# One group in TensorE's loop, U and the inverse in one tile each, and the skipped program in loops

## Chip, cores, metric

One core of a Trainium2 chip. The metric is the device time of one execution of the whole program, in microseconds (us). Engines in this text: PE (TensorE), PEld (its weight loads), DVE (VectorE), ACT (ScalarE), POOL (GpSimd), SP (SyncE, which here only issues DMAs).

## What is computed

A decoder layer with norms behind its three parts. Batch 4, 1024 tokens, width 256; only the first part, a gated recurrence of inner width 512, is touched by the change.

```python
xi, z = split(x @ Win.T)                      # 512 each
log_lam = -8 * softplus(omega) * sigmoid(xi @ Wl.T + bl); lam = exp(log_lam)
v = xi @ Wv.T + bv
h = xi[:, 0]
for t in 1..1023:                             # a Householder reflection, then a decay
    Qh = h - 2 * v[t] * (v[t] . h) / (v[t] . v[t])
    h  = lam[t] * Qh + (1 - lam[t]) * xi[t]
x = layernorm(x + (silu(z) * h_all) @ Wout.T)
x = layernorm(x + align(ctx, x))              # DTW alignment of the context to x
x = layernorm(x + real(ifft(fft(x) @ w)) + bias)
```

## The kernel before

The program is five blocks, one after the other, each closed by a barrier of all engines: the recurrence, a general recurrence that is run only when a flag is set (with these inputs it isn't, and each engine jumps over its own program of it), projection and distances, alignment, output.

The recurrence goes over time in NG = 8 groups of GT = 128 steps, each of NCH = 4 chunks of L = 32 steps. The 512 channels are CT = 4 tiles of 128 partitions, the batch lies beside them (CB = 16). Within a chunk the reflections are solved together: prefix sums S of the gates give the factors exp(slope * S) and its inverse; U is V times the first, K is V times the second, KB's other half is X (the input term, made by `make_b`) times the inverse. `gram` multiplies U by KB into a 32x32 matrix for each chunk and batch (128 small matmul and as many weight loads), whose unit triangular inverse T is made in four levels that go back and forth between PE (`level_y`, `level_t`), ACT (`evac_y`) and DVE (`level`). The inverse is stored in Sd. Then the chain, which is sequential over chunks: `chain_q` (U times the last h), `chain_start` on DVE (E's first column, then qs), `chain_p` (qs times Sd), `chain_end` on DVE (two products and a scan that gives H, L625, L629, L631), and `gate`, which multiplies H into the output.

The engines run the same software pipeline, `group_loop`: `body(-1)`, a loop of three turns with two bodies each (g = 0 to 5, with the parity of g as a Python number, so that tiles with two buffers are addressed statically), `body(6)`, `body(7)`. Body g does four things: the chain of group g; V's last tile and X of group g+1 with the makes (U, K, B, KB and `make_a`), its gram and levels; and the projections l (the gates), z and most of V for group g+2. On PE the projections are a stream of 32 steps (two LDWEIGHTS and two MATMUL each, L176) that fills the gaps of the chain at the places `P0_AT`, `Q_AT`, `GRAM_AT`, `LEVEL_AT`: V's last tile and the first X behind `chain_p` 0, half of the last X behind `chain_p` 2.

On DVE the order of a body is: `chain_end` 0; then for n = 1, 2, 3: one half of the make, `chain_start` n, the other half, `chain_end` n, where the make is U for n = 1, K for n = 2, B for n = 3; then `make_kb`, `make_a`, `t_start` and four times `prefix`, `gate`, `level`. `make_u` waits for V of all tiles and for `s_gex` (ACT's `grow`, which wrote exp(slope S) into U's own tile); `make_k` waits for `s_ginv`, the four exponentials that ACT makes in place of S; `make_b` waits for ACT's copies of X of all tiles (`ev["x"]`) and for `s_lam`.

On ACT the order is: V's last tile (L369), the four exponentials of S (L420), the four of lam (L423), the four copies of X (L426), a wait for H of the group's last chunk, l (L364), z (L359), `evac_y` between them, `grow` (L393) and V.

U has two tiles (one lies in the space of the token tiles, `x_all` in the profile), and Sd has two. `carry()` (L206) is a weight load and a matmul of one bf16 column on a tile of zeros that stands behind a wait at each level.

Of the kernel before, what the change touches and what calls it, by code (L numbers as in the profile page):

```python
# [12 lines left out]
P = 128  # L13
# [35 lines left out]
def recurrence_block(nc, dram, HG, X1, ahead, cst):  # L49
# [8 lines left out]
    with ExitStack() as ctx:  # L58
# [22 lines left out]
        U = [homes[3].rearrange("p (s l) -> p s l", s=SEG), sb("U1", [P, SEG, L])]  # L81
# [12 lines left out]
        Sd = [sb(f"Sd{i}", [P, NCH, B, L]) for i in range(2)]  # L94
# [15 lines left out]
        ld = {k: sem("ld_" + k) for k in ("in", "w", "small", "x0", "x1")}  # L110
# [18 lines left out]
        def _(sp_):  # L129
            def load_x(g, par):  # L130
                for k in range(KD):
                    sp_.dma_start(xT[:, par, k], dram["x_t"][k][:, :, bass.ds(g * GT, GT)]).then_inc(ld[f"x{par}"], 16)
# [36 lines left out]
        def _(te):  # L169
            def multiply(kind, par, c, k):  # L170
# [5 lines left out]
                return te.matmul(PJ[c][:, :], lhs, xT[:, par, k, :, :], start=(k == 0), stop=(k == KD - 1))  # L176

            def project(kind, G, par, c, k0=0, k1=KD):
                if k0 == 0:
# [4 lines left out]
                    if not (start and kind == "z"):  # L184
                        te.wait_ge(ev[before[kind][0]], CT * (G - before[kind][1]) + c + 1)
                    if kind == ("z" if start else "l") and c == 0:
                        te.wait_ge(ld[f"x{par}"], (G - par + 2) * (8 * KD))
# [5 lines left out]
            def gram(G, par):  # L193
                te.wait_ge(s_kb, 3 * (G + 1))
                te.wait_ge(s_u, 2 * (G + 1))
                for n in range(NCH):
                    for c in range(CT):
                        for b in range(B):
                            s = (n * CT + c) * B + b
                            last = te.matmul(GR[L * b:L * b + L, 2 * L * n:2 * L * (n + 1)], U[par][:, s, :],  # L200
# [26 lines left out]
            def chain_q(g, par, n):  # L227
                te.wait_ge(s_h, NCH * g + n + 1)
                h0 = H[n - 1]
                for c in range(CT):  # L230
                    for b in range(B):
                        last = te.matmul(CQ[L * b:L * b + L, 0:1], U[par][:, (n * CT + c) * B + b, :],
                                         h0[:, c * B + b, L:L1], start=(c == 0), stop=(c == CT - 1))
                last.then_inc(pe_q, 1)

            def chain_p(g, par, n):
# [3 lines left out]
                te.matmul(CP[:, 0:P], qs[:, 0:1].broadcast_to([P, P]), Sd[par][:, n, :, :],  # L240
# [36 lines left out]
            te.wait_ge(s_const, 10)  # L277
# [67 lines left out]
            group_loop(te, body, count_outside)  # L345

        @block.scalar
        def _(act):
# [33 lines left out]
            act.wait_ge(s_const, 10)  # L382
# [15 lines left out]
            grow(0, 0)  # L398
# [13 lines left out]
            def body(g, par, chain, do_vx, do_zl):  # L412
# [46 lines left out]
                if do_zl:  # L459
                    if chain:  # L460
                        act.wait_ge(pe_q, NCH * (g + 1))
                    grow(g + 2, par)
# [6 lines left out]
        def _(dve):  # L469
            consts = [(lam[0], 0.0), (lam[1], 0.0), (S, 0.0), (keep, 1.0), (E, 0.0), (Sd[0], 0.0), (Sd[1], 0.0), (idle, 0.0)]  # L470
# [5 lines left out]
            dve.wait_ge(s_const, 10)  # L476
# [50 lines left out]
            def make_u(G, par, i):  # L527
# [4 lines left out]
                dve.wait_ge(s_gex, CT * (G + 1))  # L532
                dve.tensor_tensor(U[par][:, half(i), :], U[par][:, half(i), :], V[par][:, half(i), :], ALU.mult).then_inc(s_u, 1)

            def make_k(G, par, i):
# [10 lines left out]
            def make_b(G, par, i):  # L546
                dve.wait_ge(ev["x"], CT * (G + 1))
# [4 lines left out]
                dve.scalar_tensor_tensor(X[par][:, half(i), :], lam[par][:, half(i), 1:L1], 1.0, X[par][:, half(i), :],  # L552
                                         ALU.subtract, ALU.mult).then_inc(s_nb, 1)

            def make_kb(G, par):
                dve.wait_ge(s_nb, 2 * (G + 1))
# [36 lines left out]
            def level(G, par, lv):  # L593
# [10 lines left out]
                else:  # L604
                    for b in range(B):
                        q = slice(L * b, L * b + L)
                        dve.transpose(Sd[par][q, :, b, :], Tm[q, :, :]).then_inc(s_t, 1)
# [54 lines left out]
            def body(g, par, do_chain, do_vx, do_zl):  # L662
                nxt = 1 - par
                makes = (make_u, make_k, make_b)
# [4 lines left out]
                for n in range(1, NCH):  # L669
                    if do_vx:  # L670
                        makes[n - 1](g + 1, nxt, 0)
# [4 lines left out]
                    if do_vx:  # L676
                        makes[n - 1](g + 1, nxt, 1)
# [54 lines left out]
def general_recurrence_block(nc, dram, HG, X1, ahead, cst):  # L732
# [3 lines left out]
    with ExitStack() as ctx:  # L736
# [3 lines left out]
        def sem(name):  # L740
# [18 lines left out]
        tm = sb("g_tm", [P, 12])  # L759
        s = {k: sem("g_" + k) for k in ("w", "x", "wc", "wce", "init", "pj", "sig", "ev", "lam", "evz", "fix", "nb",  # L760
                                        "pr", "sum", "step", "done", "again", "out", "mom", "dev", "inv", "norm")}
# [35 lines left out]
        def _(te):  # L797
            def program():
# [10 lines left out]
                def body(g, first):  # L809
                    te.wait_ge(s["x"], (g + 1) * (16 * KD))  # L810
                    if not first:
                        te.wait_ge(s["done"], g)
# [19 lines left out]
                groups(te, body)  # L832
                te.wait_ge(s["done"], NG)
                te.wait_ge(s["again"], 16 * EARLY_TILES)
# [9 lines left out]
        def _(act):  # L844
            def program():
# [22 lines left out]
                groups(act, body)  # L868
                for n in range(EARLY_TILES):
                    act.wait_ge(s["mom"], 2 * n + 2)  # L870
# [1104 lines left out]
```

## Time and profile before

| | us |
|---|---|
| median of 3 runs | 709.8 |
| lowest, highest | 707.68, 717.93 |
| the profiled execution, its time | 708.78 |
| its span | 706.7 |
| recurrence, from its first matmul to ACT's last instruction | 7.6 to 397.0 |

The rows come from that one execution. Times are microseconds from the span's start. A row of the timeline gives start, duration, engine, line, operation, what is written and read, how many instructions are merged in it, and in brackets how long the engine was idle before it and what released it ("issue": nothing that the profile shows; "PEq": PE's sequencer). MATMUL rows merged over several instructions give the stretch they cover. f32 matmuls appear as two MATMUL and two LDWEIGHTS each.

### The profile page before, as it was taken

What the parts mean: (1) busy time and instruction counts of PE and PEld (TensorE: products, weight loads), DVE (VectorE), ACT (ScalarE), POOL (GpSimd) and SP (SyncE); (2) the same over time, 40 slices, a digit from 0 to 9 for tenths busy, and PEclk for the clock granted to TensorE, in tenths of its full rate; (3) what the DMA queues carried; (4) which work ended last, traced back from release to release, by engine and by line L of the source; (5) the groups of instructions that cost most, each with busy time, mean ns of one, the idle gap of its engine ahead of it and who ended that gap; (6) DMA issues with size and microseconds to landing.
All of it is one profiled execution on the core that took longest, in us unless ns stands there. A gap on an engine that the chain in (4) does not pass through costs nothing. (4 is left out here: it accounts for less than half of the span.)

```text
span 706.7 us, 23844 instructions
## 1 busy us (share of the span) xinstructions
PE 581.9 (82%) x10043; PEld 355.9 (50%) x10048; DVE 567.0 (80%) x1781; ACT 342.6 (48%) x768; POOL 14.4 (2%) x26
## 2 busy tenths in 40 slices
PE   5899999998899989999878299898778544657996
PEld 2344444443444444444466177676676332545884
DVE  4047797997979888898988579866989888886995
ACT  1376554645445563654511154454124241756897
POOL 0000000000000000000000140000001000000000
PEclk9999999999999999999999699998558555556999
DMA  9001010100101002000100250002000000000113
GB/s 307 2 1 31 2 31 4 31 3 3 31 3 31 3 3 67 2 31 4 61 3 1 62 139 3 2 3 68 15 5 1 1 2 4 3 4 1 59 62 120
DMA packets 22480, 21.34 MB, mean 30 GB/s; under 512 B 1066, under 2 KB 20837, under 8 KB 22373
## 3 DMA queue, kind: packets, MB, share of 16 engines
q1 hardware_dynamic: 22373, 19.77, 9.1%
q8 instruction: 84, 1.38, 0.8%
q14 instruction: 23, 0.19, 0.1%
HBM read 15.58 MB, written 4.19 MB: 28 GB/s over the span
## 5 line engine op out<-in xcount | busy, mean ns | idle before, releaser
L176 PE MATMUL bank<-x_all 128*128 128x512 f32 x512 | 252.8, 619 | 15.7 <-DMA x_all<-in_x_t 7.6
L176 PEld LDWEIGHTS bank<-x_all 128*128 128x128 f32 x512 | 88.9, 192 | 93.3 <-issue 77.8
L1112 PE MATMUL b_bank<-wout,HG 128*128 128x256 f32 x176 | 45.5, 403 | 13.1 <-PEq L736 12.5
L1112 PEld LDWEIGHTS b_bank<-wout,HG 128*128 128x128 f32 x176 | 33.0, 198 | 19.3 <-issue 12.6
L521 DVE TENSOR_TENSOR_SCAN S<-keep,lam 128x528 f32<-128x528 f32 x32 | 39.9, 1255 | 2.0 <-DVE St L590 1.2
L631 DVE TENSOR_TENSOR_SCAN H<-lam,E 128x528 f32<-128x528 f32 x32 | 40.2, 1258 | 1.1
L1486 PE MATMUL c_bank<-unit,Zd 32*32 32x32 bf16 x616 | 20.8, 193 | 23.6 <-DVE Zd L1717 19.6
L1439 PE MATMUL c_bank<-tri,Zd 32*32 32x32 f32 x1472 | 29.5, 253 | 10.7 <-issue 9.0
L364 ACT ACTIVATE lam<-bank,bias 128x512 f32<-128x512 f32 x32 | 20.1, 693 | 36.8 <-DVE H L631 32.6
L1717 DVE TENSOR_TENSOR_SCAN Zd<-F,Zd 128x65 bf16<-128x65 bf16 x93 | 32.8, 353 | 4.4 <-ACT F L1582 0.8
L1677 DVE TENSOR_TENSOR_SCAN HG<-HG 128x65 f32<-128x65 f32 x92 | 32.6, 354 | 4.5 <-ACT HG L1593 1.1
L359 ACT ACTIVATE HG<-bank 128x512 f32 (+1 forms) x32 | 18.7, 594 | 33.2 <-PE bank L176 33.2
L1439 PEld LDWEIGHTS c_bank<-tri,Zd 32*32 32x32 f32 x1472 | 28.1, 175 | 12.8 <-issue 12.8
L1796 PE MATMUL d_bank<-Mf,x2T 128*128 128x256 f32 x128 | 32.8, 378 | 0.0
L206 PEld LDWEIGHTS bank<-idle 128*32 128x32 bf16 x64 | 5.9, 92 | 50.2 <-ACT Ym L374 23.3
L369 ACT ACTIVATE V<-bank,bias 128x512 f32<-128x512 f32 x32 | 20.8, 677 | 20.0 <-PE bank L176 20.0
L1181 ACT ACTIVATE sd<-mv,eps 128x1 f32<-128x1 f32 x22 | 6.5, 294 | 47.1 <-DVE mv L1252 47.1
L1486 PEld LDWEIGHTS c_bank<-unit,Zd 32*32 32x32 bf16 x616 | 13.3, 98 | 31.6 <-DVE Zd L1717 24.3
L1145 PE MATMUL b_bank<-ctxT,x1T 128*32 128x77 f32 x1024 | 23.1, 232 | 6.6 <-DVE Zd L1283 6.6
L388 ACT ACT_TABLE_LOAD x22 | 28.2, 1283 | 0.4
L374 ACT ACTIVATE Ym<-bank 128x128 f32<-128x128 f32 x32 | 8.9, 277 | 36.5 <-PE bank L215 36.4
L597 DVE TENSOR_TENSOR gm<-bank,tri 128x128 f32<-128x128 f32 x32 | 9.3, 292 | 19.6 <-PE bank L224 19.6
(253 smaller groups left out, 1248.2 us busy)
## 6 DMA issues: line engine op xcount, KB each, us to landing
x_all<-in_x_t SPq DMA_DIRECT2D x16, 256.0 KB, 3.0
x_all<-in_x_tok SPq DMA_DIRECT2D x8, 512.0 KB, 5.4
out_y<-x_all SPq DMA_DIRECT2D x8, 512.0 KB, 2.9
HG<-in_wlv_t SPq DMA_DIRECT2D x1, 2048.0 KB, 11.1
x_all<-in_win_t SPq DMA_DIRECT2D x1, 1024.0 KB, 4.9
ctxT<-in_ctx_t SPq DMA_DIRECT2D x1, 616.0 KB, 5.4
HG<-in_win SPq DMA_DIRECT2D x1, 512.0 KB, 6.3
wout<-in_wout_t SPq DMA_DIRECT2D x1, 512.0 KB, 7.4
```

What stands on the lines that cost most here:

```text
L176: return te.matmul(PJ[c][:, :], lhs, xT[:, par, k, :, :], start=(k == 0), stop=(k == KD - 1))
L369: act.activation(seg(V[par], c), bank_view(c), ACT.Identity, bias=bias[:, 1, c:c + 1]).then_inc(ev["v"], 1)
L388: act.activation(tab[:, i:i + 1], cst["eps"][:, 0:1], function)
L521: dve.tensor_tensor_scan(flat(S, n), keep[:, :, :].rearrange("p s l -> p (s l)"), flat(lam[par], n), 0.0, ALU.mult, ALU.add).then_inc(s_sc ...
L631: dve.tensor_tensor_scan(h1[:, :, :].rearrange("p s l -> p (s l)"), flat(lam[par], n), E[:, :, :].rearrange("p s l -> p (s l)"), 0.0, ALU. ...
L1112: last = te.matmul(PO[n % 2][:, 0:D], token_tile(HG[:, c], i), wout[:, c, :], start=(c == 0), stop=(c == CT - 1))
L1145: last = te.matmul(PD[jb % 2][L * b:L * b + L, HR * h:HR * h + HR], own, half_rows(ctxT[:, k, b, :], h), start=(k == 0), stop=(k == KD - 1))
L1439: last = te.matmul(turned[i % 2][q, at:at + CW], src, cst["tri"][q, 0, :], start=True, stop=True)
L1486: te.matmul(out, E[q, k, m], plus, start=True, stop=False)
L1677: dve.tensor_tensor_scan(R[:, k + 1, 1:RW], M[:, k % RING, :], Dk[:, k, :], R[:, k + 1, 0:1], ALU.min, ALU.add).then_inc(s_row, 1)
L1717: dve.tensor_tensor_scan(S[:, k, 1:TW], F[:, k, 0:LC + 1], E[:, k, 0:LC + 1], S[:, k, 0:1], ALU.add, ALU.mult).then_inc(s_path, 1)
L1796: last = te.matmul(PF[j % 4][:, 0:D], x2T[:, j % 4, k, :], Mf[:, k, :], start=False, stop=(k == KD - 1))
```

## The change

In the recurrence:

- PE's loop holds one body instead of two. It is a loop of three turns around one of two turns, whose counter is the parity, and xT is addressed with it at run time. The other engines keep their loop of two bodies.
- U is one tile. `grow` writes the exponentials into a new tile Ex, and `make_u` writes U = Ex * V by chunks (quarters), each behind the `chain_q` of the group before that reads the same chunk.
- `make_b` works in quarters as well, and the order of the makes around the chain is new: K's first half ahead of `chain_start` 1, U's first two quarters behind it; K's second half ahead of 2, a U quarter and a B quarter behind it; two B quarters ahead of 3, a U quarter and a B quarter behind it.
- Sd is one tile.
- PE issues `carry()` behind the wait ahead of V's last tile and of the first l.
- The loads of x count on one semaphore; in the loop they wait for the first l of the group before instead of its predecessor's last x.

In the general recurrence, which is jumped over: PE's groups are one loop (the first is no longer written apart), and its ten output tiles are a loop of one body, for which ACT copies each tile's operands to fixed places (hb, xb).

```diff
-        U = [homes[3].rearrange("p (s l) -> p s l", s=SEG), sb("U1", [P, SEG, L])]
+        U = homes[3].rearrange("p (s l) -> p s l", s=SEG)
+        Ex = sb("Ex", [P, SEG, L])
...
-        Sd = [sb(f"Sd{i}", [P, NCH, B, L]) for i in range(2)]
+        Sd = sb("Sd", [P, NCH, B, L])
...
+            sp_.wait_ge(ld["x"], 16 * KD)
             load_x(1, 1)
...
-                    sp_.wait_ge(pe["x"], (pair * 2 + (par - 1)) * CT)
+                    sp_.wait_ge(pe["l"], (pair * 2 + (par - 1)) * CT + 1)
                     load_x(pair * 2 + par, par)
...
-                return te.matmul(PJ[c][:, :], lhs, xT[:, par, k, :, :], start=(k == 0), stop=(k == KD - 1))
+                return te.matmul(PJ[c][:, :], lhs, xT[:, at(par), k].rearrange("p o b t -> p (o b) t"), start=(k == 0), stop=(k == KD - 1))
...
+                    if not isinstance(par, int) and (kind, c) in (("v", CT - 1), ("l", 0)):
+                        carry()
...
-            group_loop(te, body, count_outside)
+            body(-1, 1, False, True, True)
+            with te.Fori(0, NG // 2 - 1) as pair:
+                with te.Fori(0, 2) as par:
+                    body(pair * 2 + par, par, True, True, True)
+            body(NG - 2, 0, True, True, False)
+            count_outside()
+            body(NG - 1, 1, True, False, False)
...
-            def grow(G, par):
+            def grow(G):
                 act.wait_ge(s_scan, NCH * (G + 1))
+                if not (isinstance(G, int) and G == 0):
+                    act.wait_ge(s_u, NCH * G)
                 for c in range(CT):
-                    act.activation(seg(U[par], c), seg(S, c)[:, :, :, 0:L], ACT.Exp,
+                    act.activation(seg(Ex, c), seg(S, c)[:, :, :, 0:L], ACT.Exp,
                                    scale=slope[:, 0, c:c + 1]).then_inc(s_gex, 1)
...
-            def make_u(G, par, i):
+            def make_u(G, par, n):
+
+                own = slice(n * CB, (n + 1) * CB)
+                dve.wait_ge(s_gex, CT * (G + 1))
+                if not (isinstance(G, int) and G == 0):
+                    dve.wait_ge(pe_q, NCH * (G - 1) + n + 1)
+                dve.tensor_tensor(U[:, own, :], Ex[:, own, :], V[par][:, own, :], ALU.mult).then_inc(s_u, 1)
+
+            def make_k(G, par, i):
                 dve.wait_ge(ev["v"], CT * (G + 1))
...
             def make_b(G, par, i):
+
+                own = slice(i * CB, (i + 1) * CB)
                 dve.wait_ge(ev["x"], CT * (G + 1))
...
-                makes = (make_u, make_k, make_b)
+
+                def makes(n, after):
+
+                    if n == 1 and not after:
+                        make_k(g + 1, nxt, 0)
+                    if n == 1 and after:
+                        make_u(g + 1, nxt, 0)
+                        make_u(g + 1, nxt, 1)
+                    if n == 2 and not after:
+                        make_k(g + 1, nxt, 1)
+                    if n == 2 and after:
+                        make_u(g + 1, nxt, 2)
+                        make_b(g + 1, nxt, 0)
+                    if n == 3 and not after:
+                        make_b(g + 1, nxt, 1)
+                        make_b(g + 1, nxt, 2)
+                    if n == 3 and after:
+                        make_u(g + 1, nxt, 3)
+                        make_b(g + 1, nxt, 3)
...
                 for n in range(1, NCH):
                     if do_vx:
-                        makes[n - 1](g + 1, nxt, 0)
+                        makes(n, False)
...
                         chain_start(g, par, n)
                     if do_vx:
-                        makes[n - 1](g + 1, nxt, 1)
+                        makes(n, True)
...
-                def body(g, first):
+                with te.Fori(0, NG) as g:
                     te.wait_ge(s["x"], (g + 1) * (16 * KD))
...
-                for n in range(EARLY_TILES):
-                    if n >= 1:
-                        te.wait_ge(s["norm"], n)
+                with te.Fori(0, EARLY_TILES) as n:
+                    te.wait_ge(s["norm"], n + 1)
+                    te.wait_ge(s["copy"], n * 2 + 2)
                     for c in range(CT):
-                        te.matmul(bank[4][:, 0:D], token_tile(HG[:, c], n), ahead["wout"][:, c, :], start=(c == 0), stop=False)
-                    te.matmul(bank[4][:, 0:D], cst["eye"][:, :], X1[:, n, :], start=False, stop=True).then_inc(s["out"], 1)
+                        te.matmul(bank[4][:, 0:D], hb[:, c, :], ahead["wout"][:, c, :], start=(c == 0), stop=False)
+                    te.matmul(bank[4][:, 0:D], cst["eye"][:, :], xb[:, :], start=False, stop=True).then_inc(s["out"], 1)
```

## Rows read from the trace of the kernel before

**Rows 1.** The page: busy time and share of the span.
```profile
PE 581.9 (82%) x10043; PEld 355.9 (50%) x10048; DVE 567.0 (80%) x1781; ACT 342.6 (48%) x768; POOL 14.4 (2%) x26
```

**Rows 2.** Window of body 1: length, busy of PE, PEld, DVE, ACT, POOL, clock, DMA.
```profile
125.30:168.00 42.70, 39.04 (x592) 18.35 (x593) 37.77 (x62) 23.27 (x40) 0.00 (x0) 1.00 0.05 14
```

**Rows 3.** Timeline of PE in body 1 up to gram.
```profile
125.30 0.49 PE L240 MATMUL bank<-Sd,qs 128*128 128x128 f32 x2 [0.17 <-DVE Sd L607]
...
130.48 0.43 PE L240 MATMUL bank<-Sd,qs 128*128 128x128 f32 x2
...
134.17 0.43 PE L232 MATMUL bank<-H,U 128*32 128x1 f32 x32 [0.69 <-DVE H L631]
...
139.41 0.43 PE L232 MATMUL bank<-H,U 128*32 128x1 f32 x32
...
145.25 1.98 PE L176 MATMUL bank<-x_all 128*128 128x512 f32 x4 [0.63 <-ACT lam L364]
147.16 1.99 PE L200 MATMUL bank<-KB,x_all 128*32 128x64 f32 x128
```

**Rows 4.** Timeline of DVE in body 1.
```profile
128.90 1.20 DVE L533 TENSOR_TENSOR x_all<-x_all,V 128x1024 f32<-128x1024 f32 x1
...
130.09 0.27 DVE L616 TENSOR_SCALAR qs<-bank,negc,w 128x1 f32<-128x1 f32 x1
130.28 1.22 DVE L533 TENSOR_TENSOR x_all<-x_all,V 128x1024 f32<-128x1024 f32 x1
131.41 0.68 DVE L625 TENSOR_TENSOR E<-V,bank 128x512 f32<-128x512 f32 x1
...
135.42 1.22 DVE L539 TENSOR_TENSOR KB<-V,S 128x1024 f32<-128x1024 f32 x1
...
137.99 1.26 DVE L631 TENSOR_TENSOR_SCAN H<-lam,E 128x528 f32<-128x528 f32 x1
```

**Rows 5.** Timeline of ACT in body 1.
```profile
127.54 0.69 ACT L369 ACTIVATE V<-bank,bias 128x512 f32<-128x512 f32 x1 [1.42 <-PE bank L176]
128.13 2.63 ACT L420 ACTIVATE S<-S,slope 128x528 f32<-128x528 f32 x4
...
136.94 0.60 ACT L426 ACTIVATE X<-bank 128x512 f32<-128x512 f32 x1 [2.25 <-PE bank L176]
...
144.50 2.44 ACT L364 ACTIVATE lam<-bank,bias 128x512 f32<-128x512 f32 x4 [5.44 <-DVE H L631]
```

**Rows 6.** The line of `carry()`: shortest, median and longest in ns.
```profile
L206 PEld LDWEIGHTS bank<-idle x64: 92/92/93, 70.2 to 372.2; 128*32 128x32 bf16 x64
```

**Rows 7.** Timeline, body 0: exponentials of S, first make.
```profile
86.90 2.63 ACT L420 ACTIVATE S<-S,slope 128x528 f32<-128x528 f32 x4
...
87.22 1.20 DVE L533 TENSOR_TENSOR U<-U,V 128x1024 f32<-128x1024 f32 x1
```

**Rows 8.** Timeline of PE: heads of bodies 2 and 4.
```profile
168.00 0.48 PE L240 MATMUL bank<-Sd,qs 128*128 128x128 f32 x2 [2.21 <-issue]
...
253.39 0.48 PE L240 MATMUL bank<-Sd,qs 128*128 128x128 f32 x2 [1.73 <-issue]
```

**Rows 9.** Windows behind those two heads, columns as in rows 2.
```profile
170.00:172.00 2.00, 2.00 (x3) 0.67 (x2) 1.23 (x1) 0.56 (x1) 0.00 (x0) 0.50 0.00 0
...
253.00:257.00 4.00, 3.61 (x10) 1.66 (x10) 3.02 (x4) 1.37 (x3) 0.00 (x0) 1.00 0.01 4
```

**Rows 10.** Timeline of PE in body 2 around gram.
```profile
191.13 1.99 PE L200 MATMUL bank<-KB,U 128*32 128x64 f32 x128
...
194.38 0.30 PE L232 MATMUL bank<-H,U 128*32 128x1 f32 x14 [1.11 <-issue]
```

**Rows 11.** DMA queues from 84 to 125 us: packets, MB, share of 16 engines.
```profile
q8 instruction: 5, 0.08, 0.8%
```

**Rows 12.** Timeline of SP and PE at the flagged seam.
```profile
397.39 8.76 SPq L46 DMA_DIRECT2D x_all<-in_x_tok  x5
...
403.37 3.75 PE L1112 MATMUL b_bank<-wout,HG 128*128 128x256 f32 x8 [12.46 <-PEq L736]
```

More of the change, by code:

```diff
@@ L108, in recurrence_block @@
         win_x = HGf[:, 2 * CT * DI:2 * CT * DI + CT * D].rearrange("p (i d) -> p i d", i=CT)
-        ld = {k: sem("ld_" + k) for k in ("in", "w", "small", "x0", "x1")}
+        ld = {k: sem("ld_" + k) for k in ("in", "w", "small", "x")}
         s_const, s_wc, s_wce, s_slope = sem("s_const"), sem("s_wc"), sem("s_wce"), sem("s_slope")
@@ L199, in gram @@
                             s = (n * CT + c) * B + b
-                            last = te.matmul(GR[L * b:L * b + L, 2 * L * n:2 * L * (n + 1)], U[par][:, s, :],
+                            last = te.matmul(GR[L * b:L * b + L, 2 * L * n:2 * L * (n + 1)], U[:, s, :],
                                              KB[:, s, :, :], start=(c == 0), stop=(c == CT - 1))
@@ L231, in chain_q @@
                     for b in range(B):
-                        last = te.matmul(CQ[L * b:L * b + L, 0:1], U[par][:, (n * CT + c) * B + b, :],
+                        last = te.matmul(CQ[L * b:L * b + L, 0:1], U[:, (n * CT + c) * B + b, :],
                                          h0[:, c * B + b, L:L1], start=(c == 0), stop=(c == CT - 1))
@@ L239, in chain_p @@
                 te.wait_ge(s_qs, NCH * g + n + 1)
-                te.matmul(CP[:, 0:P], qs[:, 0:1].broadcast_to([P, P]), Sd[par][:, n, :, :],
+                te.matmul(CP[:, 0:P], qs[:, 0:1].broadcast_to([P, P]), Sd[:, n, :, :],
                           start=True, stop=True).then_inc(pe_p, 1)
@@ L459, in body @@
                 if do_zl:
-                    if chain:
-                        act.wait_ge(pe_q, NCH * (g + 1))
-                    grow(g + 2, par)
+                    grow(g + 2)
                     for c in range(1, CT - 1):
@@ L469, in _ @@
         def _(dve):
-            consts = [(lam[0], 0.0), (lam[1], 0.0), (S, 0.0), (keep, 1.0), (E, 0.0), (Sd[0], 0.0), (Sd[1], 0.0), (idle, 0.0)]
+            consts = [(lam[0], 0.0), (lam[1], 0.0), (S, 0.0), (keep, 1.0), (E, 0.0), (Sd, 0.0), (idle, 0.0)]
             for i, (t, val) in enumerate(consts):
@@ L551, in make_b @@
                 dve.wait_ge(s_lam, CT * (G + 1))
-                dve.scalar_tensor_tensor(X[par][:, half(i), :], lam[par][:, half(i), 1:L1], 1.0, X[par][:, half(i), :],
+                dve.scalar_tensor_tensor(X[par][:, own, :], lam[par][:, own, 1:L1], 1.0, X[par][:, own, :],
                                          ALU.subtract, ALU.mult).then_inc(s_nb, 1)
             def make_kb(G, par):
-                dve.wait_ge(s_nb, 2 * (G + 1))
+                dve.wait_ge(s_nb, NCH * (G + 1))
                 dve.tensor_tensor(KB[:, :, 1, :], X[par][:, :, :], S[:, :, 1:L1], ALU.mult).then_inc(s_kb, 1)
@@ L759, in general_recurrence_block @@
         tm = sb("g_tm", [P, 12])
+        hb = sb("g_hb", [P, CT, P])
+        xb = sb("g_xb", [P, D])
         s = {k: sem("g_" + k) for k in ("w", "x", "wc", "wce", "init", "pj", "sig", "ev", "lam", "evz", "fix", "nb",
-                                        "pr", "sum", "step", "done", "again", "out", "mom", "dev", "inv", "norm")}
+                                        "pr", "sum", "step", "done", "again", "copy", "out", "mom", "dev", "inv", "norm")}
         SOPS = 8
@@ L807, in program @@
                 te.wait_ge(s["init"], 2)
-                def body(g, first):
+                with te.Fori(0, NG) as g:
                     te.wait_ge(s["x"], (g + 1) * (16 * KD))
-                    if not first:
-                        te.wait_ge(s["done"], g)
+                    te.wait_ge(s["done"], g + 1)
                     for n in range(4 * CT):
@@ L868, in program @@
                 groups(act, body)
+                act.activation(tm[:, 11:12], cst["eps"][:, 0:1], ACT.Copy).then_inc(s["norm"], 1)
+                act.wait_ge(s["done"], NG + 1)
+                act.wait_ge(s["again"], 16 * EARLY_TILES)
                 for n in range(EARLY_TILES):
+                    if n >= 1:
+                        act.wait_ge(s["out"], n)
+                    act.activation(hb[:, :, :], HG[:, :, n % B, n // B * P:(n // B + 1) * P], ACT.Copy).then_inc(s["copy"], 1)
+                    act.activation(xb[:, :], X1[:, n, :], ACT.Copy).then_inc(s["copy"], 1)
                     act.wait_ge(s["mom"], 2 * n + 2)
@@ L882, in program @@
                 dve.wait_ge(s["init"], 2)
+                dve.memset(co[:, :], 0.0).then_inc(s["done"], 1)
+                dve.wait_ge(s["done"], 1)
                 def body(g, first):
```

31 lines of the change are left out of this document (13 added, 18 removed).

## Prediction

> **What bounds the kernel now.** I read the page first: PE is busy 82% of the span and DVE 80% [rows 1], so neither share decides. The change touches only the recurrence loop (about 64 to 391 us) and the seam behind it, so I cut that stretch into windows of one body each. In body 1, from 125.30, PE is busy 39.04 of 42.70 us and DVE 37.77 [rows 2]. Both are nearly full, so the timelines of PE, DVE and ACT have to show who waits for whom.
>
> PE in body 1 [rows 3]: `chain_p` 0 at 125.30, `chain_p` 1 at 130.48, `chain_q` 2 at 134.17 (0.69 idle for H of chunk 1), `chain_q` 3 at 139.41, z of group 3 at 145.25 (0.63 idle for ACT), gram at 147.16. From `chain_p` 0 to gram is 21.86 us. On DVE [rows 4] a chunk takes 5.14 us without a gap (130.28 to 135.42): one half of U, KB or X, E and qs, the other half, then the three instructions that give H. ACT [rows 5] starts z's way free: its first copy into lam, at 144.50, has waited 5.44 us for H of the last chunk, and PE's z waits for that copy. So from 128.90 to 145.25 the path is DVE's chain, and whatever delays DVE there delays gram one for one. From gram to the next body PE is the path, 18.8 us (147.16 to the next head at 168.00, less the 2.04 of a jump, below); DVE's levels answer inside it.
>
> **The change, part by part.**
> *First K half moved up.* Before, DVE's first make (128.90) is a half of U, for which exponentials and V were ready. After, it is the first half of K, which needs all four of ACT's exponentials of S. ACT starts these at 128.13, when V of the last c (127.54, 0.69 long) is out, and takes 2.63 us: ready at 130.76 [rows 5]. So K starts about 130.80, not 128.90: DVE waits 1.90. Queued behind it on DVE are E's copy and qs of chunk 1, for which `chain_p` 1 waits on PE, with only about 0.1 us to spare (qs 130.09 + 0.27 = 130.36 against 130.48). Nothing covers the wait. PE will idle about 1.9 us before `chain_p` 1.
> *First B quarter moved up.* After, a quarter of X is made behind qs of chunk 2; before, in chunk 3. It waits for ACT's copies of X of all c. The last one follows qs 2, `chain_p` 2 and a matmul: it starts at 136.94 and ends at 137.54, with qs 2 out at 135.50 (the instruction behind it starts at 135.42) [rows 4, 5]. The distance to qs 2 is fixed, since that matmul stands behind `chain_p` 2. U's quarter fills 0.60 of it, so DVE waits 137.65 (0.1 for the signal) - 135.42 - 0.60 = 1.6. The rest of chunk 2 is behind it; `chain_q` 3 had 0.2 us to spare (H of chunk 2 at 139.25), so PE idles about 1.5 before it.
> *Same work in more pieces.* Six halves become two halves and eight quarters. A half takes 1.20, and its successor starts 1.13 behind (130.28 to 131.41); a 128x512 instruction lasts 0.68 [rows 4], so about 0.60 behind. 2 x 1.13 + 8 x 0.60 - 6 x 1.13 = 0.28 a body.
> *carry()*, twice a body: an instruction pair each whose weight load takes 92 ns [rows 6]; the one ahead of V is on the path to K, 0.1, the one ahead of l lies under DVE's chain.
> Sum for body 1: 1.90 + 1.6 + 0.28 + 0.1 = 3.9. Bodies that open without a gate (0, and 2 and 4, where it falls into the jump's stop) reach the first make earlier: in body 0 it starts at 87.22 and the exponentials end at 86.90 + 2.63 = 89.53, a wait of 2.3 [rows 7], so 4.3 there. Body 6 has no jump at its head and the same makes: as body 1. Four bodies at 3.9, three at 4.3: **28.5 us**. The opening body(-1) has no chain; its longer makes end before PE is ready for gram: nothing. Bounds: from below both waits hidden, 7 x 0.28 = 2; from above 4.6 a body, 32.
>
> *PE's loop jumps.* Before, the loop turns back twice (heads of bodies 2 and 4). There PE stands 2.21 and 1.73 us with releaser "issue"; the head of body 1, reached without a jump, waits 0.17 [rows 3, 8]. So a jump costs 2.04 and 1.56, mean 1.8. After, PE turns back at the heads of bodies 1 to 5: three jumps more, **5.4 us**, behind which the whole body is queued (V, the exponentials, K). After the 2.21 us stop the granted clock was 0.50 from 170 to 172 us (1.2 GHz), and 1.00 in the 4 us around the 1.73 us one's end [rows 9]: one fall in two jumps. With it the body's way to gram is 23.13 us (168.00 to 191.13 [rows 8, 10]) against 21.86 in body 1: 1.3 longer. In the new order only the part that makes V late counts, four of the eight slow matmuls; I take 1.0. Three jumps more at one in two: **1.5 us**, bounds 0 and 5.
>
> *Instruction blocks.* Behind gram of the loop's first half, in `chain_q` 0, PE stops on "issue" once more, 1.11 at 194.38 [rows 10] (1.11 is the longest of three like it, I take 0.97 for the mean): 2.9 us in the three bodies. Gram and `chain_q` issue 320 instructions in 2.3 us, and the instruction queue that I take for PE's brings 5 packets of 16 KB, 80 KB, in a body [rows 11], for the 592 matmuls and 593 loads of a body [rows 2] and its waits; where a block ends inside gram, its successor is late. Four of the seven grams aren't hit, so it depends on where the code lies. After, one body serves all six groups: no stop (-2.9) or six (+3.0). I take 0.
> *U's quarters, one Sd, loads.* The U quarters come behind the `chain_q` that frees them (that wait is already `chain_start`'s), so nothing. Loads of x are triggered by the first l instead of the last x, two instructions of PE later, and are wanted a body later: nothing; without that cover it would be that 1 us a body. Only such loads stand behind them on SP. One memset less on DVE lies under the loads at the start.
> *General path.* It isn't run, only jumped over. From SP's first issue behind the barrier (397.39) to PE's restart at 403.37 is 6 us [rows 12], with the flag's load, the jump and a barrier in it. PE's skipped program has 130 matmuls before and 53 after (16, then 32 a group written once instead of twice, then 5 a tile written once instead of ten times), each of four instructions as every f32 matmul here (two loads, two matmuls): some 550 and some 230 with the waits. ACT's program grows by 20. I take -1; bounds -3 (PE's jump was the last and is gone) and +0.5.
>
> Sum: 28.5 + 5.4 + 1.5 + 0 - 1 = 34.4 on the profiled execution's 708.8 (span 706.7 and 2.1 around it), 743.2. The median of the runs, 709.8, is 1.0 above that execution, inside what runs differ; I say **743**, +4.7%.
>
> A rule weighed against this: the Trainium skill, Runtime: NRT & Kernel Launch, "Instruction fetch mechanics", says instructions stream in 16 KiB blocks and a taken branch whose target is outside a two-block window waits for a fetch. By that rule all five jumps pay, as in the sum. The same section gives PE 128 KiB of instruction memory; if that kept a loop, one body would fit, which is the first rival beside its size.
>
> **Rivals.**
> *The shorter loop stays resident in PE's instruction memory.* A body fetches 80 KB now [rows 11], a turn of two bodies 160; one body might be kept where two aren't. Against: nothing in the trace shows a kept block. Then no jump and no block costs: 743.2 - 5.4 - 1.5, less the old 3.6 of jumps, 1.3 of clock and 2.9 of blocks: 728.5. Chance 0.21.
> *The new idle times throttle PE.* Each body gets stops of 1.9 and 1.5 us more. For: 2.21 us was followed by a fall. Against: 1.73 was not. If one a body leads to a fall, 7 x 1.3 more: 752.3. Chance 0.13.
> *The moved makes don't wait.* One mechanism on the other side: ACT's exponentials of S are out before DVE asks, and so the chain stays as it is. It decides at 128.90: they'd have to end 1.9 us earlier. Against: ACT takes the last V at 127.54 and is not idle behind it. Then 708.8 + 2 + 5.4 + 1.5 - 1 = 716.7, within 2%. Chance 0.09.
> *Short code pays everywhere:* no waits, a resident loop (3.6 + 1.3 + 2.9 = 7.8 less) and a seam 3 shorter: 708.8 + 2 - 7.8 - 3 = 700.0, still within 2%. Chance 0.02.
> The forecast has 0.54, own range 736 to 750 (blocks 3 either way, clock 1.5 down and 3.5 up, makes 4 up at most). 0.01 is left for what none of these names.
>
> **The numbers.** About 2% is what a measurement of this kernel can tell from no change: 724 and up is slower. Forecast, resident and throttled all lie there: 0.54 + 0.21 + 0.13 = 0.88, less 0.03 for a resident case under 724 (makes at less than their sum): 0.85. Within: 0.09 + 0.02 + 0.03 = 0.14. Faster 0.01. The range 725 to 756 holds the forecast's own, the resident case and the throttled one, and leaves out the last two and the tails.
>
> **What would show it.** On DVE, in each loop body, about 1.9 us or more idle before the first K half with ACT's exponential of S as releaser, and 1.6 before the first X quarter with ACT's copy of X; PE idle about 1.9 before `chain_p` 1 and 1.5 before `chain_q` 3; bodies of 44.5 us (21.9 + 3.9 to gram, 18.8 from there) plus a jump. "Issue" of 1.6 to 2 us at the heads of bodies 1 to 5; if those are under 0.3 and the packets of PE's instruction queue vanish in the loop, the loop is resident. A granted clock under 1 in every body would show throttling. It would be wrong if DVE's chunks stay at 5.14 us.

## The result and the profile after

| | before | after |
|---|---|---|
| median | 712.83 us (6 runs) | 731.09 us (6 runs) |
| lowest to highest | 707.68 to 721.74 | 728.74 to 733.43 |
| span of the profiled execution | 706.7 | 729.1 |

The ratio is 1.0255, 95% interval 1.0214 to 1.0296: slower, by less than the +4.7% that were forecast. The profiled execution's own difference, 22.4 us, can be followed in the trace. It is larger than the 18.3 us between the medians, since the profiled execution of the kernel before was a quick one, 4.1 under its median.

First the windows of bodies 0 to 6 of the changed kernel (length, busy time of PE, PEld, DVE, ACT, POOL, granted clock, DMA); [rows 2] is the one of body 1 before.

```profile
84.54:130.50 45.96, 40.24 (x594) 18.59 (x595) 36.85 (x64) 22.67 (x39) 0.00 (x0) 1.00 0.05 13
130.50:175.36 44.86, 40.12 (x595) 18.52 (x595) 37.55 (x65) 22.69 (x39) 0.00 (x0) 1.00 0.04 12
175.36:221.00 45.64, 41.59 (x594) 19.41 (x595) 37.63 (x65) 22.66 (x39) 0.00 (x0) 0.96 0.04 11
...
310.80:355.57 44.77, 40.13 (x594) 18.51 (x594) 37.55 (x65) 22.60 (x39) 0.00 (x0) 1.00 0.03 12
355.57:401.76 46.19, 36.61 (x615) 24.94 (x615) 37.23 (x80) 13.79 (x27) 0.00 (x0) 0.93 0.08 25
```

An undisturbed body takes 44.86 us. Before it was 42.70 less the jump's 2.04 at its end, 40.66. DVE's busy time is as before (37.55 against 37.77): the 4.2 us are waits. The timeline of DVE in body 1 shows them, the counterpart of [rows 4]:

```profile
132.85 1.26 DVE L651 TENSOR_TENSOR_SCAN H<-lam,E 128x528 f32<-128x528 f32 x1
136.34 1.22 DVE L557 TENSOR_TENSOR KB<-V,S 128x1024 f32<-128x1024 f32 x1 [2.24 <-ACT S L436]
137.48 0.17 DVE L634 COPY E<-H 128x16 f32<-128x16 f32 x1
137.57 0.27 DVE L636 TENSOR_SCALAR qs<-bank,negc,w 128x1 f32<-128x1 f32 x1
...
142.96 0.68 DVE L547 TENSOR_TENSOR x_all<-Ex,V 128x512 f32<-128x512 f32 x1
145.11 0.69 DVE L572 SCALAR_TENSOR_TENSOR X<-lam,X 128x512 f32<-128x512 f32 x1 [1.47 <-ACT X L442]
```

K's first half has waited 2.24 us for ACT's exponentials of S, with qs of chunk 1 behind it, and the B quarter 1.47 for ACT's copy of X. ACT's side of it, the counterpart of [rows 5]:

```profile
133.63 2.62 ACT L436 ACTIVATE S<-S,slope 128x528 f32<-128x528 f32 x4
...
144.48 0.60 ACT L442 ACTIVATE X<-bank 128x512 f32<-128x512 f32 x1 [2.89 <-PE bank L182]
...
153.80 2.44 ACT L378 ACTIVATE lam<-bank,bias 128x512 f32<-128x512 f32 x4 [7.21 <-DVE H L651]
```

The list of waits, cut to the bodies with a chain (84 to 400 us), adds them up: total, times, longest.

```profile
ACT lam L378 <- DVE H L651: 43.3, 6, 7.2
...
DVE KB L557 <- ACT S L436: 14.8, 7, 2.7
...
DVE X L572 <- ACT X L442: 10.7, 7, 1.8
```

25.5 us in seven bodies. On PE the same appears as idle time before `chain_p` 1 and `chain_q` 3, and at the heads something is missing; this is PE's timeline of body 1 and its successor's head, against [rows 3] and [rows 8]:

```profile
130.50 0.48 PE L248 MATMUL bank<-Sd,qs 128*128 128x128 f32 x2 [0.26 <-DVE Sd L627]
131.02 3.70 PE L182 MATMUL bank<-x_all 128*128 x8
...
137.89 0.49 PE L248 MATMUL bank<-Sd,qs 128*128 128x128 f32 x2 [1.75 <-DVE qs L636]
...
148.47 0.43 PE L240 MATMUL bank<-H,x_all 128*32 128x1 f32 x32 [1.15 <-DVE H L651]
...
156.47 1.99 PE L208 MATMUL bank<-KB,x_all 128*32 128x64 f32 x128
...
175.36 0.48 PE L248 MATMUL bank<-Sd,qs 128*128 128x128 f32 x2 [0.26 <-DVE Sd L627]
```

PE's loop has turned back ahead of 130.50 and ahead of 175.36, and in front of each `chain_p` 0 there is 0.26 us, for Sd, and no "issue". The DMA queues tell why. First the packets of the instruction queue before the change, in the whole trace and in the window 125.3 to 335.4 us, which is the loop behind its first body:

```profile
q8 instruction: 84, 1.38, 0.8%
...
q8 instruction: 27, 0.44, 0.9%
```

And now, in the whole trace and in the window 84.5 to 130.5 us:

```profile
q8 instruction: 57, 0.93, 0.5%
...
q8 instruction: 5, 0.08, 0.7%
```

In the window 130.5 to 355 us, the other five turns, there is no row of that queue at all, where the old loop had 27 packets. Of the loops only PE's is another, so in this stretch the queue is PE's. The body that was fetched in the first turn stayed. The stop behind gram (1.11 in [rows 10]) is there once, in the first turn (0.89 at 113.57), and not again.

At the flagged seam, SP's first issue behind the barrier and PE's restart, against [rows 12]:

```profile
422.21 4.53 SPq L46 DMA_DIRECT2D x_all<-in_x_tok  x5
424.07 3.06 PEld L1156 LDWEIGHTS b_bank<-wout,HG 128*128 128x128 f32 x8 [8.53 <-issue]
424.10 3.75 PE L1156 MATMUL b_bank<-wout,HG 128*128 128x256 f32 x8 [8.37 <-PEq L774]
```

1.9 us instead of 6.0. The sum over the trace, from gram to gram: the first gram comes 0.5 later (65.20 against 64.73); from it to the eighth 317.3 us instead of 292.1, +25.1; from there to PE's restart 41.6 instead of 46.5, -4.9 (4.1 of it the seam); the rest 305.0 instead of 303.3, +1.7. Together 22.4.

### The profile page after: what moved, and what is told of

The parts are those of the page before. It is cut to its first block and busy times, and to the rows that moved or that the text cites. A ratio compares the mean times of both kernels' runs of the same rounds, so it can differ in the third digit from the quotient of the medians.

```text
span 729.1 us, 24002 instructions
## 1 busy us (share of the span) xinstructions
PE 591.0 (81%) x10055; PEld 358.8 (49%) x10060; DVE 571.6 (78%) x1812; ACT 344.4 (47%) x768; POOL 13.4 (2%) x26
## 5 line engine op out<-in xcount | busy, mean ns | idle before, releaser
L182 PE MATMUL bank<-x_all 128*128 (+1 forms) x512 | 254.7, 621 | 16.6 <-DMA x_all<-in_x_t 8.2
L1530 PE MATMUL c_bank<-unit,Zd 32*32 32x32 bf16 x616 | 20.8, 193 | 23.3 <-DVE Zd L1761 19.3
L214 PEld LDWEIGHTS bank<-idle 128*32 128x32 bf16 x76 | 7.0, 92 | 54.7 <-ACT Ym L388 23.3
L557 DVE TENSOR_TENSOR KB<-V,S 128x1024 f32<-128x1024 f32 x16 | 19.4, 1214 | 17.2 <-ACT S L436 17.2
L442 ACT ACTIVATE X<-bank 128x512 f32<-128x512 f32 x32 | 18.6, 593 | 29.5 <-PE bank L182 29.2
L248 PE MATMUL bank<-Sd,qs 128*128 128x128 f32 x64 | 16.0, 334 | 16.7 <-DVE qs L636 15.0
L572 DVE SCALAR_TENSOR_TENSOR X<-lam,X 128x512 f32<-128x512 f32 x32 | 21.1, 682 | 10.7 <-ACT X L442 10.7
L248 PEld LDWEIGHTS bank<-Sd,qs 128*128 128x128 f32 x64 | 9.9, 194 | 38.3 <-DVE qs L636 30.6
```

The lines of the kernel that those rows point to most:

```text
L182: return te.matmul(PJ[c][:, :], lhs, xT[:, at(par), k].rearrange("p o b t -> p (o b) t"), start=(k == 0), stop=(k == KD - 1))
L248: te.matmul(CP[:, 0:P], qs[:, 0:1].broadcast_to([P, P]), Sd[:, n, :, :], start=True, stop=True).then_inc(pe_p, 1)
L572: dve.scalar_tensor_tensor(X[par][:, own, :], lam[par][:, own, 1:L1], 1.0, X[par][:, own, :], ALU.subtract, ALU.mult).then_inc(s_nb, 1)
L1530: te.matmul(out, E[q, k, m], plus, start=True, stop=False)
```

## The experiments

All are edits of the changed kernel.

**Both waits taken out by another order of the makes.**

```diff
-  n=1: K0 | U0 U1     n=2: K1 | U2 B0        n=3: B1 B2 | U3 B3
+  n=1: U0 | U1        n=2: K0 | U2 K1        n=3: B0 B1 | U3 B2 B3
```

(left of the bar is ahead of `chain_start` n; K in halves, U and B in quarters; `make_u`, now the first, takes over the wait for V)

> The changed kernel with its makes in another order around the chain, so that neither the first K half nor a B quarter stands where its operand is late: one U quarter ahead of qs of chunk 1 and one behind it; K's first half ahead of qs 2, a U quarter and K's second half behind it; two B quarters ahead of qs 3, the last U quarter and two B quarters behind it. Same instructions, same loop on PE. Theory (the two waits of the makes, 14.8 us and 10.7 us in the seven bodies of the changed kernel's trace, are the loss): 25 us less than the changed kernel's 731, so 704 to 708, below the kernel before, since the shorter loop's gains of some 8 us stay. Rival 1 (PE's run-time address of xT and the two extra carry() are most of the loss, and the DVE waits only follow PE): 722 to 730. Rival 2 (it is DVE's smaller pieces): 722 to 730, and DVE's chunks stay over 6 us.

Measured: 712.35 us (12 runs), ratio to the kernel before 1.0011, interval 0.9982 to 1.0040. Against the changed kernel that is 1.0255 - 1.0011 = 2.4%, 17 us. From the first gram to the eighth the trace has 294.0 us instead of 317.3: 23.3 less. The two waits are the loss; both rivals, which left 722 to 730, fall. But it isn't the 704 to 708 expected. Two things beside the loop are in the way. The start: the first gram comes at 67.08 instead of 65.20, and the granted clock fell in the opening (0.91 in the window 34 to 52 us, 1.00 in the changed kernel's). The end: from the eighth gram to the restart it is 43.9 instead of 41.6. The granted clock fell once more there, 0.56 from 368 to 370 us and 0.59 from 370 to 372, and four matmuls of an output tile took 2.07 us where they otherwise take 1.13; the changed kernel has 1.00 from 382 to 394 us, behind its eighth gram.

```profile
368.41 2.07 PE L265 MATMUL bank<-wout,HG 128*128 128x256 f32 x4
```

And the kernel isn't faster than before the change, because its body takes 41.88 us against 40.66. This is DVE in body 3 of this run:

```profile
216.78 0.67 DVE L551 TENSOR_TENSOR x_all<-Ex,V 128x512 f32<-128x512 f32 x1
217.36 0.18 DVE L635 COPY E<-H 128x16 f32<-128x16 f32 x1
217.94 0.28 DVE L637 TENSOR_SCALAR qs<-bank,negc,w 128x1 f32<-128x1 f32 x1 [0.40 <-PE bank L240]
218.13 0.68 DVE L551 TENSOR_TENSOR x_all<-Ex,V 128x512 f32<-128x512 f32 x1
219.17 0.69 DVE L646 TENSOR_TENSOR E<-V,bank 128x512 f32<-128x512 f32 x1 [0.36 <-PE bank L248]
```

With only a quarter ahead of qs 1, DVE is there before `chain_q` 1 is done (0.40) and later before `chain_p` 1 (0.36). Before the change a half of U covered both. PE itself reaches `chain_p` 1 5.48 us behind `chain_p` 0 (213.27 to 218.75) where it took 5.18 before [rows 3]. So of the 1.2 us that a body is longer, the rows show 0.76 of idle time on DVE, and 0.28 was reckoned for the smaller pieces. No run takes these apart.

**Only K's wait taken out.**

```diff
-  n=1: K0 | U0 U1     n=2: K1 | U2 B0        n=3: B1 B2 | U3 B3
+  n=1: U0 | U1        n=2: K0 | K1 U2 B0     n=3: B1 B2 | U3 B3
```

> The changed kernel, but K's halves are both made around qs of chunk 2 (U quarters stand around qs 1); the B quarter stays behind qs 2, where it waits for ACT's copy of X. Theory: only the K wait goes, 14.8 us in seven bodies: 731 - 15 = 714 to 718; the B wait gets shorter than 1.47 a body where K's second half, now ahead of it, fills it (1.13 of it), then down to 707. Rival (K's wait is hidden behind PE): no change, 729 to 733.

Measured: 710.94 us (10 runs), ratio 0.9997 (0.9966 to 1.0028); gram to gram 297.5, 19.8 less than the changed kernel. K's wait is gone from its list of waits. B's is there with 0.3 us a body instead of 1.5, as K's second half, moved ahead of the B quarter, fills most of it; the expectation allowed for that.

```profile
DVE X L573 <- ACT X L442: 2.3, 7, 0.3
```

An undisturbed body takes 42.3 us.

**Only B's wait taken out.**

```diff
-  n=1: K0 | U0 U1     n=2: K1 | U2 B0        n=3: B1 B2 | U3 B3
+  n=1: K0 | U0 U1     n=2: K1 | U2           n=3: B0 B1 | U3 B2 B3
```

> The changed kernel, but all four B quarters are made around qs of chunk 3; K's first half stays ahead of qs 1. Theory: only the B wait goes, 10.7 us in seven bodies, so 731 - 10.5 = 719 to 722. Rival (PE would have to wait there anyway): over 726.

Measured: 725.98 us (4 runs), ratio 1.0221 (1.0174 to 1.0269), so 0.3% under the changed kernel by the ratios, with intervals that overlap; by its median, just short of the rival's 726, it misses the 719 to 722 expected. The trace separates them: gram to gram 307.9, 9.4 less; the wait of K is unchanged and that of B is gone.

```profile
DVE KB L557 <- ACT S L436: 14.8, 7, 2.7
```

The profiled execution started 2.4 us later (first gram at 67.61) with the same fall of the clock as above, which eats part of it. In the loop the term is as expected (9.4 for 10.7 of wait); in the total it isn't resolved.

**PE's loop back to two bodies.**

```diff
-            body(-1, 1, False, True, True)
-            with te.Fori(0, NG // 2 - 1) as pair:
-                with te.Fori(0, 2) as par:
-                    body(pair * 2 + par, par, True, True, True)
-            body(NG - 2, 0, True, True, False)
-            count_outside()
-            body(NG - 1, 1, True, False, False)
+            group_loop(te, body, count_outside)
```

> The changed kernel with one part undone: PE's loop holds two bodies with the parity as a constant, as before the change, and without the two extra carry() in it. Theory (a loop of one body stays in PE's instruction memory, one of two is fetched anew each turn): PE's instruction queue brings 5 or 6 packets of 16 KB in every body again, PE stands 1.5 to 2.2 us on no visible releaser at the heads of bodies 2 and 4 and some 1 us behind gram once a turn: 731 + 3.6 + 2 + up to 1.3 for a fall of the clock, less 1 for the carry() and address instructions, so 735 to 738. Rival (the fetches are hidden and the shorter loop gained nothing): 729 to 732.

Measured: 742.39 us (4 runs), ratio 1.0434 (1.0382 to 1.0487), 11 us over the changed kernel and 4 over the 738 expected at most; gram to gram 324.2, 6.9 more. The fetches are back. PE's heads of bodies 2 and 4, the stops behind gram, and the queue in the window 224 to 320 us:

```profile
178.90 0.48 PE L248 MATMUL bank<-Sd,qs 128*128 128x128 f32 x2 [1.74 <-issue]
...
272.44 0.48 PE L248 MATMUL bank<-Sd,qs 128*128 128x128 f32 x2 [2.96 <-issue]
...
303.31 0.30 PE L240 MATMUL bank<-H,x_all 128*32 128x1 f32 x14 [1.27 <-issue]
...
q8 instruction: 12, 0.20, 0.9%
```

Two jumps cost 1.6 and 2.8 over the 0.17 of a head without one, and three stops 0.99, 0.88 and 1.27 instead of the single 0.89: 6.6 us, less 0.3 a body from `chain_p` 0 to 1 (7.09 against 7.39), the price of carry() and of run-time addresses, 1.8 in six. That leaves some 2 of the 6.9. The granted clock is 0.96 in four of the six bodies of the loop here and in one of the changed kernel's; what each fall costs I didn't separate. The shorter loop's gain is real and about these 7 us. The rest of the 11 isn't in the loop: the profile starts 1.9 us later, and behind the seam it takes 307.4 instead of 305.0.

**The general path as before.** `general_recurrence_block` of the kernel before in the changed kernel; nothing in the recurrence differs.

```diff
-                with te.Fori(0, NG) as g:
+                def body(g, first):
...
-                with te.Fori(0, EARLY_TILES) as n:
...
+                groups(te, body)
...
+                for n in range(EARLY_TILES):
```

> The changed kernel with the general path's programs as before the change (they are jumped over in both). Theory (the seam is as long as PE's jump over its own skipped program; short, the target is already fetched): from SP's first issue behind the recurrence's barrier to PE's restart 5.98 us as before the change instead of 1.85, so 731 + 4 less what the next block gives back at its start (the changed kernel's rest is 1.6 longer): 733 to 736. Rival (the seam got shorter because the whole program is, wherever the instructions are saved, or by chance of where a block ends): 1.9 and 730 to 732.

Measured: 735.43 us (4 runs), ratio 1.0342 (1.0283 to 1.0401). That is 4.3 us over the changed kernel by the medians and 0.9% by the ratios, whose intervals overlap; the kernel before had a median of 709.43 beside this run and of 712.83 beside the changed kernel, so the total is no finer than that. The trace has the seam itself. SP issues at 422.62, PE restarts at 428.92, 6.3 us:

```profile
422.62 9.57 SPq L46 DMA_DIRECT2D x_all<-in_x_tok  x5
...
428.92 1.62 PE L1150 MATMUL b_bank<-wout,HG 128*128 128x256 f32 x3 [12.77 <-PEq L774]
428.96 0.09 DVE L1240 MEMSET ones<- 128x32 f32 x1 [7.80 <-PEq L774]
```

From there to the end it takes 303.8, against 305.0 in the changed kernel and 303.3 before: of the seam's 4.4, 1.2 were given back. That the seam hangs on the skipped program is shown. Where a block of instructions happens to end doesn't decide it: in all ten traces with the short program the seam takes 1.9 us, though PE's code ahead of it differs between them by up to a body of the loop. Which engine's jump it is was not taken apart. DVE's first instruction behind the seam has waited 7.80 us for PE's sequencer here and 3.39 in the changed kernel, which points at PE, and PE's program is the one that shrank most.

**How much of a loop stays?** Tiny matmuls of one column into the bank that V's last tile clears next, ahead of it, in every loop body:

```diff
                         carry()
+                        if kind == "v":
+                            for _ in range(250):
+                                te.matmul(PJ[3][0:L, 0:1], idle[:, 0:L], idle[:, 0:1], start=True, stop=True)
```

> The changed kernel with 250 tiny matmuls (one column, on the tile of zeros, into the bank that V's last tile clears next) ahead of V's last tile in each body of PE's loop: one body grows from some 1,250 PE instructions to 1,750, about 110 KB. Extra work by itself 250 x 14 ns = 3.5 us a body in seven bodies at most. Theory A (PE keeps a loop up to 128 KB): packets of its instruction queue only in the loop's first turn, no stop on no visible releaser at the heads: 731 + 6 x 3.5 = 752. Theory B (what is kept is smaller, just over one body of the changed kernel): 7 packets in every body and stops of 1.5 to 3 us at five heads, 762 or more.

> As the run with 250 tiny matmuls, with 450: one body has some 2,150 PE instructions, about 138 KB. Extra work 6.3 us a body. Theory A (PE keeps a loop up to 128 KB) and theory B alike: fetched anew in every body, 8 or 9 packets, stops of 1.5 to 3 us at the heads of bodies 1 to 5 and more stops among the fast instructions: over 731 + 6 x 6.3 + 8 = 777. If there are no packets beyond the first turn, more than 138 KB is kept and the two-body loop's fetches need another reason: 769.

With 250: 801.11 us (1 run), far over the 752 of theory A: each body is fetched again (104 packets in all, 9 in the window 199 to 257 us, which is one body) and PE stops at all five heads. With 450: 830.37 us (1 run), the same with 110 packets, 10 in that window. That is theory B, but with 9 packets a body where it said 7. Heads of bodies 1 and 2 with 250:

```profile
140.06 0.48 PE L251 MATMUL bank<-Sd,qs 128*128 128x128 f32 x2 [2.08 <-issue]
...
198.80 0.48 PE L251 MATMUL bank<-Sd,qs 128*128 128x128 f32 x2 [2.45 <-issue]
```

My price of the extra work was too low as well: 250 of them take 6.65 us, 27 ns each and not 14, the projections behind them ran at about half the speed, and from the second turn on PE also stops on "issue" among them, for 1.1 to 1.8 us. So the limit lies under 110 KB, and two smaller fillings were to find it.

> The changed kernel with 60 tiny matmuls ahead of V's last tile in each body of PE's loop: one body has some 1,390 PE instructions, 87 KB by the 16 KB a packet brings for 256. The extra work is 60 x 27 ns = 1.6 us a body. The run with 250 showed all of a 110 KB body fetched anew in every turn, the changed kernel none of its 80 KB. Theory (what is kept is six packets, 96 KB): no packets behind the first turn and no stop at the heads, 731 + 6 x 1.6 = 741 (less what falls into the wait before K). Rival (80 KB just fits): 5 or 6 packets a body and stops of 1.6 to 2.4 us at five heads, 750 or more.

> The same with 120 tiny matmuls: some 1,510 PE instructions, 94 KB, and 3.2 us of extra work a body. Theory (six packets, 96 KB, are kept, but the body needn't begin at a packet's start, so 94 KB lie in seven): fetched anew, stops at the heads, 760 or more. Rival (seven packets or 112 KB less what is ahead are kept): no packets behind the first turn, 750.

With 60: 740.99 us (1 run), 57 packets in all as without filling. With 120: 752.12 us (1 run), and

```profile
q8 instruction: 58, 0.95, 0.5%
```

in all; in the window 140 to 350 us neither run has a row of that queue, and no head waits on "issue" (0.25 to 0.27 us, for Sd). The 94 KB expected to be too much are kept; the rival of that run, 750, is what came. The limit is between some 94 and 110 KB of PE instructions. The sizes are estimates: the trace has 595 matmuls and 595 weight loads in a body of the changed kernel, with its waits some 1,250 instructions, and a body takes 5 packets of 16 KB [rows 11]; each tiny matmul adds two instructions. The 9 packets of a 110 KB body are two more than it fills. Counted with two such packets, an estimate, 94 KB come to some 126 and 110 KB to some 142, so a limit of 128 KB on all that is fetched, rather than on the body, would fit both; no run tests this.

**An attempt at a faster version.** With the waits out, level the chunks (the lines with - are the order of the first run above):

```diff
-  n=1: U0 | U1        n=2: K0 | U2 K1        n=3: B0 B1 | U3 B2 B3
+  n=1: U0 | U1 K0     n=2: K1 | U2           n=3: B0 | U3 B1        (B in halves)
```

> The changed kernel with its makes so placed that no operand is late and each chunk of the chain has about the same work: one U quarter ahead of qs 1, a U quarter and K's first half behind it; K's second half ahead of qs 2, a U quarter behind it; half of B ahead of qs 3, the last U quarter and the other half of B behind it (B in halves, as before the change). Theory (in the run with both makes late DVE idles in chunk 1 and has more in chunk 3, so a body without disturbance takes 41.9 us against 40.8 before the change): 41.4 us a body, 3 us less than that run's 712: 708 to 710, 0.5% under the kernel before. Rival (the 41.9 come from PE's run-time addresses and carry() ahead of V): no change from 712.

Measured: 709.07 us (12 runs), ratio to the kernel before 0.9978 (0.9949 to 1.0007): not shown to be faster than before. The median came as expected by luck, as the kernel before had a median of 709.43 beside this run and of 713.22 beside the first one; the reason did not come. An undisturbed body takes 42.09 us, not 41.4; gram to gram is 295.2, no less than the 294.0 of the run it was to improve on:

```profile
216.77 0.28 DVE L635 TENSOR_SCALAR qs<-bank,negc,w 128x1 f32<-128x1 f32 x1 [0.40 <-PE bank L240]
...
217.95 1.23 DVE L558 TENSOR_TENSOR KB<-V,S 128x1024 f32<-128x1024 f32 x1 [0.30 <-issue]
...
227.90 0.28 DVE L635 TENSOR_SCALAR qs<-bank,negc,w 128x1 f32<-128x1 f32 x1 [0.23 <-PE bank L240]
```

DVE still stands 0.40 before qs 1, 0.30 before K and now 0.23 before qs 3. The first order's 712 and this one's 709 aren't told apart by the ratios (1.0011 and 0.9978, with intervals that overlap), and in the loop this one is 1.2 us longer. So I can't claim an order that beats the kernel before.

## Why the prediction was right and wrong

The direction and the place of the loss were right, the time was 12 us too high, and of the cases set out it was a rival that came, the resident loop (728.5, chance 0.21), not the one I called likeliest; the forecast's own range, 736 to 750, was missed. The change was forecast at 34.4 us and is 22.4 between the profiled executions and 18.3 between the medians. The base of 709.8 was 3.0 under the later median of the kernel before, and that hid as much of the miss.

*First K half moved up: right in sum.* Predicted 1.9 in four bodies and 2.3 in three, 14.5; measured 14.8. The parts are further off than the sum: body 0 waited 2.71, bodies 1, 3 and 5 waited 2.24 where 1.9 was said, bodies 2 and 4 only 1.81 and 1.86 where 2.3 was said, and body 6 1.69. Bodies 2 and 4 had no gate at their opening before, as it fell into the jump's stop; with the stop gone the gate is back (`HG`, 0.69 us), and DVE comes to K later. PE's idle before `chain_p` 1 is 1.75 to 1.85 where 1.9 was said.

*First B quarter moved up: right.* Predicted 1.6 a body, 11.2; measured 10.7. In body 6 PE has little other work, waited 3.16 us before `chain_q` 3, and the granted clock was 0.52 in the two microseconds behind it. That body grew by 5.4 from gram to gram, not 3.9, but the waits are not why: in the run with the general path as before, whose recurrence is the same, PE waited 3.17 there and the body grew by 3.8. The clock was back at 1.00 from 378 us in that run, while here it was 0.64 from 378 to 382.

*Same work in more pieces, carry(): right in sum.* 3.9 was predicted for an undisturbed body, 4.2 measured. Of the difference, PE's way from `chain_p` 0 to V is 0.52 instead of the 0.32 of before: 0.2, where I had 0.1 for carry() and nothing for the run-time address. The run with two bodies gives 0.3 for both.

*PE's loop jumps: the step that failed.* I read the stops of 2.21 and 1.73 us as the price of a jump and multiplied it by the number of jumps. They are the price of a jump to code that is gone. Predicted +5.4 and +1.5 of clock; measured: none of five jumps costs, and the two old ones are saved, -3.6. The trace before could not decide it, since its loop was 160 KB; I had it as a rival and weighed it too low. The rule from the Trainium skill, Runtime: NRT & Kernel Launch, "Instruction fetch mechanics", that a branch whose target is outside a two-block window forces a fetch, would have put all five stops there. Here a jump over some 80 to 94 KB, five to six packets, forced none, and one over 110 KB did; the measurement decides.

*Instruction blocks: taken as 0, measured -2.0* (one stop of 0.89 instead of 2.9), for the same reason; inside the bounds.

*General path: right direction, undersized.* Predicted -1 with bounds to -3; the seam is 4.1 shorter, 1.2 to 1.7 come back in the block behind it, net about -2.5. The run with the old program shows it by itself.

*Clock: mixed.* One fall in the loop (0.96 in body 2), as before the change, and one in body 6, where the kernel before had 1.00. The fall in body 2 began 7 us behind its head, around a stop of 1.82 before `chain_p` 1, in a body whose neighbours had the same stop and no fall. The throttled rival, one fall a body, did not come.

*The rival with no waits* fell with the DVE rows; the runs that take the waits out show what it would have been, 711 to 712 with the loop's and the seam's gains in it, and not the 700 of "short code pays everywhere", as a body is 1.2 us longer even without a wait on ACT.

In the sum: 28.5 predicted for the makes against some 29.4 (7 x 4.2), and 1.3 more in body 6, a fall of the clock; against it -3.6 of jumps and -2.0 of stops, where I had +5.4, +1.5 and 0.

## What to carry to other kernels

When work is re-sliced so that a buffer can be shared, write the time at which each operand is ready beside the new slot: two instructions moved up by one slot cost 25 us here, and in another order the same instructions gave a kernel as fast as the one before. A stop at the head of a loop is not the price of a jump until the loop is known not to stay in the instruction memory: compare the packets of the instruction queue turn by turn, and ask at what size a body would stay. A skipped program costs time too; loops in a path that is never run made this seam 4 us shorter and the kernel some 2.5 to 3.2 faster.

## What the runs showed of the hardware that I had not expected

- PE keeps a loop body of up to some 94 KB of instructions and takes it again without a fetch: no packet of its instruction queue in five turns, heads with 0.26 us of wait for data alone. A body of some 110 KB is fetched anew in every turn, with stops of 1.6 to 2.5 us at each head. It is all or nothing: at 110 KB not only what is over the limit is fetched, but 9 packets a body, more than it fills.
- The seam across a skipped block took 6.0 and 6.3 us with the long program of PE and 1.9 with the short one, in ten traces.
- 250 matmuls of one column with their loads took 27 ns each, twice what each of the 32 in `chain_q` takes (0.43 us together). That isn't the clock: 60 of them took 1.64 us in a window (86.64 to 88.30) with 1.00. Behind the 250 the eight projections behind them took 6.68 us instead of 3.70, with a granted clock of 0.68 in the window 84.5 to 91.1 us, over the small ones, and 0.56 in the window 91.1 to 98 us behind them: PE was busy throughout both windows and lost its clock all the same.
- The start differs by 3.4 us between profiles, and it goes with the clock: in the five with 0.91 or 0.92 in the window 34 to 52 us the first gram is at 66.9 to 67.6, in the seven with 1.00 at 64.2 to 65.2. Each kernel has one profile, so how much of the scatter between runs of one kernel this is, isn't shown. It is why differences of 3 us were read from gram to gram and not from medians.
